# Context statistics taken within the heads of batch 1, all context tiles normalised by ScalarE

### Which function is being tuned?

```python
# layer 0, for x of (2, 256, 256), context of (2, 4096, 256), 16 heads
x = x + xattn(query=x, key=ctx, value=ctx, mask)      # softmax over 4096 keys
# layer 0, scan over 256 positions, state of 16 for each of 256 channels
xg = xn * sigmoid(xn @ Wg + bg)
def step(s, xt):
    s = einsum('bdn,dnm->bdm', s, A) + xt[..., None] * Bp
    return s, einsum('bdn,dn->bd', s, Cp) + Dp * xt
y = layernorm(scan(step, xg) + xg) * gamma + beta
...
# layer 1, cross attention: the context normalised over its 256 channels
c = (ctx - mean(ctx)) * rsqrt(var(ctx) + 1e-5) * ln1_g + ln1_b
```

### What does the change do?

VectorE takes the context statistics within the heads of batch 1: after the maxima steps of head h it reads tile h - 1, which the sync engine loads once more for that. Means, standard deviations and shifts of all 64 groups of rows stay in small tables. One square root, one reciprocal and one shift are made for all of them behind the heads. Beside the scan only loads, the normalisation (all four groups of a tile on ScalarE), transposes and stores are left. VectorE's loop over heads is unrolled for batch 1. GpSimd keeps its products of block inputs and out terms.

```diff
-        cstats = RV[:, 7712:7808].rearrange("p (s t n) -> p s t n", s=4, t=4)
...
+        cstats = RS[:, 15872:15968].rearrange("p (s t n) -> p s t n", s=4, t=4)
+        cmv = RS[:, 16128:16256].rearrange("p (e n) -> p e n", n=2)
+        crstd = RS[:, 16256:16320]
+        cshift = RS[:, 16320:16384]
...
+            def tile_load(i, u, landed):
+                sp.dma_start(ctile[:, u, :, :], ctx_t[bass.ds(i * 4, 4), :, :].rearrange("t p d -> p t d"))\
+                    .then_inc(landed[u], 16)
...
+                if b == B - 1:
+                    sp.wait_ge(pja_out, b * NPJ + RING + NPJ)
+                    for u in range(4):
+                        tile_load(u, u, stat_in)
                 with sp.Fori(1, H // KEY_SLOTS) as p:
                     for u in range(KEY_SLOTS):
                         sp.wait_ge(a_scored, (b * H + KEY_SLOTS * p + u - KEY_SLOTS + 1) * EXP_STEPS)
                         head_in(KEY_SLOTS * p + u, u)
+                        if b == B - 1:
+                            sp.wait_ge(tile_ag, (4 * p + u - 3) * 4)
+                            tile_load(4 * p + u, u, stat_in)
...
-                    sp.wait_ge(tile_norm, (4 * i + u) * 2 + 2)
-                    sp.wait_ge(tile_norm_act, (4 * i + u) * 2 + 2)
-                    tile_load(4 * i + u + 4, u)
+                    sp.wait_ge(tile_norm_act, (4 * i + u) * 4 + 4)
+                    tile_load(4 * i + u + 4, u, tile_in)
...
-            with pool.Fori(0, B * 2) as i:
-                for u in range(4):
-                    for t in range(2):
-                        pool.wait_ge(tile_rs, 4 * i + u + 1)
-
-                        pool.wait_ge(tile_turn, (4 * i + u) * 2 + 1)
-                        pool.sem_inc(waited, 1)
-                        pool.tensor_scalar(cnorm[:, u % 2, t, :], ctile[:, u, t, :], cmv[:, u, t, 0:1],
-                                           crstd[:, u, t:t + 1], ALU.subtract, ALU.mult).then_inc(tile_norm, 1)
...
+            act.wait_ge(tile_ag, B * 8 * 4)
+            act.activation(crstd[:, :], cmv[:, :, 1], ACT.Sqrt, bias=EPS).then_inc(tile_sq, 1)
             ln_sqrt(1)
...
+            def tile_normed(e, u):
+                act.wait_ge(tile_in[u], (e - u) * 4 + 16)
+                for t in range(4):
+                    act.activation(cnorm[:, u % 2, t, :], ctile[:, u, t, :], ACT.Identity,
+                                   scale=crstd[:, bass.ds(4 * e + t, 1)], bias=cshift[:, bass.ds(4 * e + t, 1)])\
+                        .then_inc(tile_norm_act, 1)
...
+                def tile_stat(e, t):
+                    if t == 0:
+                        dve.wait_ge(stat_in[e % 4], (e // 4 + 1) * 16)
+                    dve.bn_stats(cstats[:, e % 4, t, :], ctile[:, e % 4, t, :]).then_inc(tile_st, 1)
+
+                def tile_aggregate(e, t):
+                    dve.wait_ge(tile_st, e * 4 + t + 1)
+                    dve.bn_aggr(cmv[:, e * 4 + t, :], cstats[:, e % 4, t, :]).then_inc(tile_ag, 1)
+
-                def maxima(h):
+                def maxima(h, e=None):
...
                             .then_inc(a_max_taken, 1)
+                        if e is not None and i < 4:
+                            tile_stat(e, i)
+                        if e is not None and 1 <= i < 5:
+                            tile_aggregate(e, i - 1)
...
-                with dve.Fori(0, H) as h:
-                    maxima(h)
+                if b + 1 < B:
+                    with dve.Fori(0, H) as h:
+                        maxima(h)
+                else:
+                    for h in range(H):
+                        maxima(h, h - 1 if h else None)
+                    for t in range(4):
+                        tile_stat(H - 1, t)
+                    for t in range(4):
+                        tile_aggregate(H - 1, t)
                 post_dve(dve, b)
+            dve.wait_ge(tile_sq, 1)
+            dve.reciprocal(crstd[:, :], crstd[:, :]).then_inc(tile_rs, 1)
+            dve.wait_ge(tile_rs, 1)
+            dve.scalar_tensor_tensor(out=cshift[:, :], in0=cmv[:, :, 0], scalar=-1.0, in1=crstd[:, :],
+                                     op0=ALU.mult, op1=ALU.mult).then_inc(tile_shift, 1)
             added(dve, B - 1, B - 1, YA)
...
             for c in range(1, NBK):
-                tile_stats(c - 1)
-                if c >= 2:
-                    tile_reciprocal(c - 2)
                 if c < NBK - 1:
...
-            tile_stats(NBK - 1)
-            tile_reciprocal(NBK - 2)
-            tile_reciprocal(NBK - 1)
```

More of the change, by code:

```diff
@@ L232, in program @@
         xl_in = sem("context_in")
-        tile_norm, tile_turn, tile_out, tile_st = (
-            sem("tile_norm"), sem("tile_turn"), sem("tile_out"), sem("tile_stat"))
+        tile_turn, tile_out, tile_st = sem("tile_turn"), sem("tile_out"), sem("tile_stat")
         tile_ag, tile_sq, tile_rs = sem("tile_aggr"), sem("tile_std"), sem("tile_rstd")
+        stat_in = [sem(f"stat_tile_in_{i}") for i in range(4)]
         lat_copy = sem("lat_copy")
@@ L435, in context_in @@
                                  ctx_views(b)[:, :, 1024 * k:1024 * k + 1024]).then_inc(ctx_in[k], 16)
+            ctx_t = a["ctx"].rearrange("b (t p) d -> (b t) p d", p=P)
+            def tile_load(i, u, landed):
+                sp.dma_start(ctile[:, u, :, :], ctx_t[bass.ds(i * 4, 4), :, :].rearrange("t p d -> p t d"))\
+                    .then_inc(landed[u], 16)
             context_in(0)
@@ L524, in _ @@
             load(iot, "iota", moe_w_in)
[L526 to L530, removed]
             def tile_store(i, u):
@@ L538, in _ @@
                 sp.sem_inc(tile_kept[u], 16)
+            sp.wait_ge(tile_ag, B * 8 * 4)
             for u in range(4):
-                tile_load(u, u)
+                tile_load(u, u, tile_in)
             with sp.Fori(0, B * 2 - 1) as i:
                 for u in range(4):
-                    sp.wait_ge(tile_norm, (4 * i + u) * 2 + 2)
-                    sp.wait_ge(tile_norm_act, (4 * i + u) * 2 + 2)
-                    tile_load(4 * i + u + 4, u)
+                    sp.wait_ge(tile_norm_act, (4 * i + u) * 4 + 4)
+                    tile_load(4 * i + u + 4, u, tile_in)
                     tile_store(4 * i + u, u % 2)
@@ L853, in tile_turned @@
                                    bias=cols[:, C_B1 + c:C_B1 + c + 1]).then_inc(tile_out, 1)
[L855 to L862, removed]
+            def tile_normed(e, u):
[4 more added lines that the diff above has]
+                        .then_inc(tile_norm_act, 1)
+            act.wait_ge(tile_shift, 1)
             tile_normed(0, 0)
@@ L1191, in _ @@
                 for u in range(2):
-                    pe.wait_ge(tile_norm, (2 * i + u) * 2 + 2)
-                    pe.wait_ge(tile_norm_act, (2 * i + u) * 2 + 2)
+                    pe.wait_ge(tile_norm_act, (2 * i + u) * 4 + 4)
                     pe.wait_ge(tile_out, (2 * i + u) * 2 + 2)
@@ L1594, in scan @@
                 return count[0]
[L1596 to L1613, removed]
             dve.wait_ge(reversed_, TAU)
```

### Where does the old version spend its time?

The page is one execution under the profiler, slowest core; times in us unless marked ns, Lnnn a source line. Parts: engine busy times, 40 slices in busy tenths (PEclk is TensorE's granted clock), DMA queues, the critical chain, the costliest instruction groups (busy, mean ns, idle before and its releaser), DMA issues.

```text
span 2308.5 us, 42573 instructions
## 1 busy us (share of the span) xinstructions
PE 2038.2 (88%) x14132; PEld 1275.4 (55%) x14132; DVE 1501.9 (65%) x2303; ACT 1310.3 (57%) x2338; POOL 1117.5 (48%) x970
## 2 busy tenths in 40 slices
PE   6899998999971428999999999999999999988889
PEld 2545545545541324666556665576566665666766
DVE  4577754777749974666666766656666766673522
ACT  3477764677751512676676766656666766663411
POOL 3356653466654740365564655544554646554000
PEclk8999999999985559999999999999999999998759
DMA  8622319323121520000000000200000000002000
GB/s 284 155 59 59 85 65 273 59 57 58 30 83 47 189 98 37 8 8 7 0 7 7 7 5 1 80 8 1 7 7 7 7 0 7 7 0 91 1 0 10
DMA packets 55117, 111.00 MB, mean 48 GB/s; under 512 B 7644, under 2 KB 39663, under 8 KB 49263
## 3 DMA queue, kind: packets, MB, share of 16 engines
q1 hardware_dynamic: 55026, 109.80, 16.7%
HBM read 87.50 MB, written 22.28 MB: 48 GB/s over the span
## 4 chain that ended last, share of the span: by engine, by line
PE 71%; DVE 10%; ACT 9%; issue 6%; DMA 3%; POOL 1%; SPq 0%; ACTq 0%; DVEq 0%; POOLq 0%
PE proj_bank L1236 21%; PE score_bank L1318 9%; PE score_bank L1304 8%; PE proj_bank L1124 5%; PE score_bank L1084 5%; PE turn_bank L1109 3%; ACT RS L899 3%; ACT RS L936 3%; PE turn_bank L1106 3%; DMA key_parts<-RK 1%; PE score_bank L1334 1%; PE proj_bank L1109 1%; DVE RS L330 1%; PE score_bank L1346 1%; DVE RS L1645 1%
## 5 line engine op out<-in xcount | busy, mean ns | idle before, releaser
L722 POOL TENSOR_TENSOR RV<-RV,RS 128x512 f32<-128x512 f32 x480 | 612.6, 1276 | 60.2 <-ACT RS L899 23.2
L1776 DVE TENSOR_TENSOR RK<-score_bank,RK 128x512 f32<-128x512 f32 (+1 forms) x400 | 263.7, 659 | 167.3 <-PE turn_bank L1304 81.0
L1560 DVE CUSTOM_DVE_ANT_0 RS<-score_bank,RS 128x1024 bf16<-128x1024 f32 x256 | 306.0, 1223 | 100.8 <-PE score_bank L1084 96.6
L1799 DVE TENSOR_TENSOR RS<-RS,turn_bank 128x1024 f32<-128x1024 f32 (+1 forms) x288 | 311.6, 1156 | 85.2 <-PE turn_bank L1250 85.2
L936 ACT ACTIVATE RS<-score_bank 128x512 f32<-128x512 f32 (+1 forms) x432 | 247.4, 577 | 157.8 <-DVE RK L1776 123.7
L1304 PE MATMUL score_bank<-QR,RK 64*128 64x256 f32 x1632 | 291.3, 397 | 41.2 <-ACT RS L936 40.7
L722 POOL TENSOR_TENSOR RV<-RS 128x512 f32<-128x512 f32 x32 | 41.0, 1282 | 551.3 <-ACT RS L899 551.3
L899 ACT ACTIVATE RS<-RS 128x1024 f32<-128x1024 f32 (+1 forms) x288 | 289.0, 1010 | 2.6 <-DVE RS L1799 2.0
L1318 PE MATMUL score_bank<-RS,RV 128*64 128x256 f32 x2176 | 271.9, 389 | 2.5 <-ACT RS L899 2.5
L1304 PEld LDWEIGHTS score_bank<-QR,RK 64*128 64x128 f32 x1632 | 188.4, 186 | 134.0 <-ACT RS L936 89.5
L1236 PE MATMUL proj_bank<-RK,RX 128*128 128x128 f32 x2048 | 238.4, 276 | 0.0
(11 more groups left out here) (271 smaller groups left out, 3317.6 us busy)
## 6 DMA issues: line engine op xcount, KB each, us to landing
key_parts<-RK SPq DMA_DIRECT2D x32, 384.0 KB, 4.2
RS<-key_parts SPq DMA_DIRECT2D x32, 384.0 KB, 4.8
RX<-ctxT_dram SPq DMA_DIRECT2D x8, 1024.0 KB, 10.5
RS<-mask_dram SPq DMA_DIRECT2D x8, 1024.0 KB, 8.0
RS<-maskT_dram SPq DMA_DIRECT2D x8, 1024.0 KB, 7.0
RS<-key_parts SPq DMA_DIRECT2D x32, 256.0 KB, 4.8
RX<-ctx_dram SPq DMA_DIRECT2D x16, 512.0 KB, 4.1
context_normed<-RX SPq DMA_DIRECT2D x16, 512.0 KB, 2.7
```

Source lines behind the costliest of these rows:

```text
L722: pool.tensor_tensor(acc[:, u, :], bank_c(u, 0) if n == 1 else acc[:, u, :], bank_c(u, n), ALU.add)\
L1560: dve.tensor_tensor_reduce(unread[:, i % 2, :], [WIDE0, WIDE1][i % 2][:, :], maskb[:, t, c * 1024:(c + 1) * 1024], 1.0, NEG, ALU.add, ALU. ...
L1776: ins = dve.tensor_tensor(run_max[:, 0:w], bank, run_max[:, 0:w], ALU.max)
L1799: dve.tensor_tensor(x, x, TP[0][:, S:2 * S].unsqueeze(1).broadcast_to(list(x.shape)), ALU.add)\
```

### How long did it take before?

| what | value |
| --- | --- |
| median of 3 runs | 2312.02 us (2310.2 to 2314.04) |
| profiled execution, its own time | 2310.34 us |
| its span in the trace | 2308.5 us |
| TensorE matmul busy | 2038.2 us (88%) |
| VectorE busy | 1501.9 us (65%) |
| ScalarE busy | 1310.3 us (57%) |
| GpSimd busy | 1117.5 us (48%) |
| chain that ended last | PE 71%, DVE 10%, ACT 9%, issue 6% |

### What did the forecast say?

The prediction took VectorE's chain of waits in batch 1's scan as the bound: 33.6 us saved less 7 us in the heads gives 27 us, 2312 to 2285 us, range 2276 to 2298.

### Did it help?

New time over old: 0.9883, so faster.

The changed kernel takes 2284.79 us (median of 4 runs, 2283.42 to 2286.86) against 2311.7 us, a ratio of 0.9883 with a 95% interval of 0.9866 to 0.9901. The forecast was 2285 us.

A forecast was written before the change was run, and what follows sets the result against it.

The forecast's parts named there:

- The cause: Batch 1's scan on VectorE: tile statistics precede each state advance; without them 14 steps of 3.44 us, path 33.6 us shorter.
- What the heads paid: Heads of batch 1: statistics add about 1.85 us of VectorE a head, mostly absorbed; cost 0.3 us a head, 5 us.
- the first load: Heads of batch 1: waiting for the first context tile's load costs 2 us once.
- Its normalisation of all 16 tiles: Beside the scan: ScalarE takes 3.9 us a tile, 62 us, ending near 786 us, before the out products end.
- GpSimd's normalisations carried nothing else: Beside the scan: GpSimd loses its 32 normalisations, with no cost entered for it.
- the sum: Whole kernel: 33.6 us off the scan less 7 us for the heads, 27 us less.

### Why was the prediction right?

The prediction said 2285 us, and the kernel took 2284.79 us. The main cause is the one that was named. That the total was met within 0.3 us is luck: terms that were sized wrongly or left out made up for each other.

- **The cause.** The forecast was that one context tile's statistics stood in each step of the state's series on VectorE, and that a step without them would take 3.44 us. A step took 3.3 us, and the stretch from the first step to the first out product shrank from 81.8 to 46.4 us, by 35.4 us (33.6 forecast): 27.7 us in the 14 steps and 7.7 us in the last tiles' statistics and tables behind them. That it is the statistics, and not the normalisation that went to ScalarE with them, is shown by setting each part alone. With only the normalisation moved, a step still took 5.11 us and the kernel 2316.34 us, 0.14% more than before. With only the statistics moved and half of each tile still normalised by GpSimd, a step took 3.46 us and the kernel 2287.52 us, where the whole change gave 2284.79 us.
- **What the heads paid.** The forecast was 0.3 us a head and 2 us once for the first load, 7 us. The heads paid nothing for the work: their period was 14.77 us before and after, with the statistics in VectorE's idle time, which fell from 44.7 to 24.6 us over 119 maxima (some 15 heads). They paid 3.4 us once, because the first tile was asked for as the heads began and VectorE stood 2.9 us waiting for it. With the statistics taken one head later that interval was 12.43 us, as before the change (12.42), and not 15.86 us.
- **ScalarE.** Its normalisation of all 16 tiles was forecast at 62 us, done ahead of the transposes of the result. It took 3.6 us a tile, 57 us from 695.6 to 752.7 us, and nothing on the chain waited for it. Right.
- **The step that failed: GpSimd's normalisations carried nothing else.** The prediction let GpSimd's 32 normalisations go at no cost. But the last of them, which waited for VectorE's tables, had kept GpSimd busy while VectorE did its first out product, and so held GpSimd's out products 6.3 us back. With the change both engines began together, the first product took 11.92 us instead of 4.08 us, and the stretch from the first out product to the turned result grew by 5.5 us, from 32.3 to 37.8 us, which the sum did not have. With GpSimd held until VectorE's first product was done, it was 4.08 us again and the kernel took 2279.5 us, 5.3 us less than with the whole change. Either part of the change alone brings the loss: the first product took 11.98 us with only the normalisation moved, and 11.93 us with only the statistics moved, where GpSimd still normalised half of each tile but was done 10.4 us ahead of its out products.
- **How the two engines meet.** Each ran for about its own time behind the end of the other's product. With the change, GpSimd's first product ran from 775.59 to 783.79 us; VectorE's first, begun at 775.80 us, ended at 787.79 us, 4.0 us behind it (4.15 us when nothing held it); GpSimd's second, begun at 783.74 us, ended at 795.88 us, 8.1 us behind VectorE's (the first took 8.20 us); VectorE's second, begun at 792.35 us, ended at 799.91 us, 4.0 us behind that. The Trainium skill, "SBUF — State Buffer", section "Who interferes with whom", says that a VectorE instruction with two inputs in SBUF and a GpSimd instruction that reads SBUF share a port pair, and that the second to issue is blocked until the first is done. The traces agree on the full block, as these ends show. On who goes first, two rows don't fit the order of the records. In the kernel before, a normalisation whose record begins 0.08 us ahead of VectorE's first out product took 5.23 us instead of 1.22 us and ended 1.0 us behind that product. And with only the normalisation moved, GpSimd's second product of block inputs (recorded from 689.74 us) ran ahead of VectorE's first, which had been waiting since 680.34 us and ended at 706.50 us, 6.6 us behind the end of GpSimd's.
- **A small loss that stays open.** The prediction had no term for the projection behind the heads. Between VectorE's first reciprocal and its addition to the activations it took 11.6 us instead of 10.2 us. TensorE ran there at a granted clock of 0.51 (662 to 669 us), near the lower level of 1.2 GHz; before the change it was granted 0.70 (658 to 664 us), and its first four matmuls took 1.13 us instead of 2.07 us. In both kernels TensorE had stood idle for 5.2 us just before. All the runs with the statistics in the heads show 2.07 or 2.08 us there, the one with only the normalisation moved 1.13 us. Why the clock fell sooner wasn't tried.

The sum as measured: 35.4 us from the steps, less 4.0 us up to the end of the heads, 1.7 us behind them and 5.5 us in the out products, is 24.2 us; with 0.4 us more in the rest it is the 24.6 us by which the spans of the two profiled executions differ; the medians differ by 26.9 us. The forecast had 33.6 less 7. So the steps gave 1.8 us more than forecast, the heads cost 3.0 us less, and the terms that the sum did not have cost 7.2 us. VectorE's loop over the heads of batch 1 was also unrolled with the change; no run sets that apart, and the heads' period shows nothing of it.

### What carries over to other kernels?

When a step in series on one engine carries work that isn't part of the series, move that work to a stage where the same engine waits for another: here the statistics vanished into VectorE's idle time, which fell from 3.0 to 1.6 us a head, and each step became 2.0 us shorter (5.26 to 3.28 us). Have the first piece loaded a stage ahead. And when an engine is relieved of work or of a wait, ask what it will start earlier, and beside what: normalisations that looked like ballast had kept GpSimd's out products clear of VectorE's first one, which took 4.08 us then and 11.92 us without them.

### What did the runs show of the hardware?

- Out products of 128x3840, with both inputs in SBUF, took turns on VectorE and GpSimd wherever they met: VectorE's took 4.15 us alone and 7.5 to 12.0 us when GpSimd's was under way, GpSimd's first 8.2 us and its second, which waited for one of VectorE's in every run, 12.1 to 12.2 us. Which of VectorE's products was hit followed the start of GpSimd's.
- The products of block inputs, 128x3840 too and on the chain ahead of the steps, meet in the same way before and after the change. GpSimd's first began 1.2 us ahead, and VectorE's took 16.2 and 12.3 us before, 16.3 and 12.6 us after. With only the normalisation moved, VectorE's second ran while GpSimd was idle and took 6.69 us. By that row VectorE waits some 15 us there (an estimate: 16.2 and 12.3 less twice 6.7). No run tried to keep these apart.
- BatchNorm statistics of 128x256 took 422 ns between the maxima, with GpSimd at work beside them (131.4 of 220 us), against 413 ns for those of the layer norm of the same size, behind GpSimd's last product; they were not held up by it.
